# Macaron block on one core: the first feed-forward re-sequenced (four early chunks, work moved between GpSimd and VectorE), statistics per tile, affine step in PSUM

**Profile.** One profiled execution on the slowest core, in us unless ns is written; L12 is line 12 of the kernel. 1 busy time (PEld: TensorE's weight loads), 2 busy tenths in 40 slices (PEclk: granted clock), 3 DMA queues, 4 the chain that ended last, 5 costly groups with the idle time before them and its releaser, 6 DMA issues.

```text
span 210.1 us, 2831 instructions
## 1 busy us (share of the span) xinstructions
PE 197.5 (94%) x968; PEld 161.3 (77%) x968; DVE 143.4 (68%) x319; ACT 96.7 (46%) x192; POOL 55.4 (26%) x46
## 2 busy tenths in 40 slices
PE   7797489999999999899899999999999999999994
PEld 2585358788888878788688888778888888888883
DVE  3689999975769875699778697874765433344522
ACT  2464237479147655348769841252555300234300
POOL 3799564700567800019800000101000000000000
PEclk9999669999999999999999999999999999999999
DMA  6961000070000002000020000000000011000011
GB/s 179 387 208 50 0 3 0 10 317 3 0 0 0 0 3 50 0 0 2 0 53 0 2 3 0 0 0 2 3 0 0 0 52 37 14 0 0 3 50 50
DMA packets 4653, 7.78 MB, mean 37 GB/s; under 512 B 800, under 2 KB 2976, under 8 KB 4384
## 3 DMA queue, kind: packets, MB, share of 16 engines
q1 hardware_dynamic: 4208, 7.21, 10.2%
q10 hardware_dynamic: 432, 0.39, 0.7%
HBM read 6.03 MB, written 1.05 MB: 34 GB/s over the span
## 4 chain that ended last, share of the span: by engine, by line
PE 77%; DVE 15%; issue 3%; DMA 2%; POOL 1%; ACT 1%; SPq 0%; DVEq 0%
PE ring L882 46%; PE acc L882 28%; DVE hidden_T L729 4%; DMA w_raw<-w_in 2%; DVE w_split L634 2%; DVE gated L723 2%; DVE normed_T L756 1%; DVE bn L655 1%; DVE normed L673 1%; PE acc L918 1%; PE acc L985 1%; DVE residual L794 1%; DVE residual L796 1%; POOL w_split L447 1%; DVE affine_T L742 1%
## 5 line engine op out<-in xcount | busy, mean ns | idle before, releaser
L882 PE MATMUL ring<-normed_T,w_split 128*128 128x512 f32 (+1 forms) x396 | 94.1, 395 | 5.3 <-DVE gated L723 4.9
L882 PEld LDWEIGHTS ring<-normed_T,w_split 128*128 128x128 f32 x396 | 73.1, 192 | 21.6 <-DVE gated L723 6.1
L882 PE MATMUL acc<-w_split,hidden_T 128*128 128x512 f32 (+1 forms) x256 | 45.9, 339 | 0.0
L514 ACT ACTIVATE gated<-ring 128x512 f32<-128x512 f32 (+1 forms) x44 | 24.3, 558 | 46.2 <-PE ring L882 45.2
L723 DVE TENSOR_TENSOR gated<-gated,ring 128x512 f32<-128x512 f32 (+1 forms) x44 | 27.7, 634 | 24.3 <-PE ring L882 21.8
L882 PEld LDWEIGHTS acc<-w_split,hidden_T 128*128 128x128 f32 x256 | 39.5, 188 | 6.0
L729 DVE TENSOR_TENSOR hidden_T<-gated,hidden_T 128x512 fp32r<-128x512 f32 x36 | 28.7, 798 | 5.2 <-ACT hidden_T L521 4.9
L521 ACT ACTIVATE hidden_T<-gated 128x512 fp32r<-128x512 f32 x36 | 22.6, 627 | 17.5 <-DVE gated L723 16.9
L794 DVE TENSOR_TENSOR residual<-residual,acc 128x256 f32<-128x256 f32 x24 | 10.1, 419 | 20.1 <-PE acc L882 20.1
L419 POOL TENSOR_TENSOR rstd<-var_eps,minus_half 128x4 f32<-128x4 f32 x5 | 5.2, 1045 | 39.3 <-DVE var_eps L664 39.3
L882 PE MATMUL acc<-proj_split,hidden_T 128*128 128x512 f32 x64 | 13.1, 348 | 0.3 <-DVE hidden_T L852 0.2
(11 more groups left out here) (77 smaller groups left out, 192.1 us busy)
## 6 DMA issues: line engine op xcount, KB each, us to landing
w_raw<-w_in SPq DMA_DIRECT2D x8, 256.0 KB, 4.8
w_raw<-expand_in SPq DMA_DIRECT2D x1, 1152.0 KB, 5.1
w_raw<-w_in SPq DMA_DIRECT2D x1, 1024.0 KB, 7.2
out<-residual SPq DMA_DIRECT2D x8, 128.0 KB, 1.7
residual<-x_in SPq DMA_DIRECT2D x6, 128.0 KB, 6.6
w_raw<-proj_in SPq DMA_DIRECT2D x1, 512.0 KB, 6.7
normed<-normed SPq DMA_DIRECT2D x4, 128.0 KB, 2.2
residual<-x_in ACTq DMA_DIRECT2D x2, 128.0 KB, 3.0
```

What stands on the lines that cost most here:

```text
L514: nc.scalar.activation(gated[:, n % GATE_BUFS, 0:w], ring_bank(s)[:, 0:w], ACT.Silu if s[0] == "up" else ACT.Gelu).then_inc(act_ready, 1)
L882: return nc.tensor.matmul(out, stationary, moving, start=start, stop=stop)
```

**Starting point.**

| what | before |
| --- | --- |
| median of 3 runs (lowest to highest) | 212.81 us (212.47 to 213.4) |
| the profiled execution | 212.27 us |
| its span in the profile | 210.1 us |
| mean granted TensorE clock | 0.984 |
| PE busy | 197.5 us, 94% of the span |
| DVE busy | 143.4 us, 68% |
| ACT busy | 96.7 us, 46% |
| POOL busy | 55.4 us, 26% |

**Task.**

```python
x = x + 0.5 * ffn(layernorm(x), W1, W2, W3)        # x: (2, 512, 256)
x = x + attn(layernorm(x), gamma, beta, expand, project, pos_mult)   # attn adds its own input as well
x = x + 0.5 * ffn(layernorm(x), W1, W2, W3)

def ffn(x, W1, W2, W3):                             # H = 1024
    hidden = silu(x @ W1.T) * (x @ W3.T)
    hidden = fwht(hidden)                           # Walsh-Hadamard over H, scaled by 1/sqrt(H)
    return hidden @ W2.T

def attn(x, gamma, beta, expand, project, pos_mult):
    h = layernorm(x) * gamma + beta
    query, key, linear, pre_gelu = split(h @ expand.T)     # 32, 32, 512, 512 columns
    geglu = linear * gelu(pre_gelu)
    local, value = geglu[..., :256], geglu[..., 256:]
    scores = query @ key.T / sqrt(32) + causal_mask_with_slope(softplus(pos_mult))
    attn = softmax(scores) @ value
    return x + concat([local, attn]) @ project.T
```

**Patch.**

- Steps: three of the second batch row's up chunks now precede the had steps, and a fourth stands between them (EARLY is 4, was 1); two spare hidden slots lie in the buffer that held raw weights. The transposes "t" of the attention's first row stand together; scores, qk rows, loc, av and val of the attention are re-ordered.
- The first W1/W3 chunk is loaded in two halves on two queues; the identity matrix is made on GpSimd and not loaded; the Hadamard matrix is loaded later. The first two up chunks are computed in column halves, both left halves first.
- W1/W3 low parts of chunks 0 to 2 are made on VectorE, those of 3 to 7 on GpSimd. The first two stages of W2's mixing stay on GpSimd in pieces of 256 columns, interleaved with those splits; the third stage and W2's low parts move to VectorE, after the last up chunk of the first row.
- The gated product of the first six up chunks is written to PSUM (banks 2 and 3 of acc) and not to SBUF.
- Statistics of attention and second feed-forward are taken tile by tile after each residual sum; only the variance step remains at the end.
- The affine step (gamma, beta) writes its result into the free half of the PSUM bank it reads from.
- VectorE takes the had and pt evictions ahead of the pending low part of a gate, ScalarE likewise; softmax scaling of row 0 is delayed and interleaved.

```diff
@@ -38,10 +38,12 @@
 EPS = 1e-5
 SCALE = float(QK) ** -0.5
 MASKED = 3.0e38
-HIDDEN_SLOTS = NC + 1
+EARLY = 4
+HIDDEN_SLOTS = NC + EARLY - 1
 GATE_BUFS = 3
-POOL_W13_SPLITS = 2
-WARM_UP, WARM_UP_AFTER_T = 10, 2
+DVE_W13_SPLITS = 3
+PSUM_PRODUCTS = 6
...
@@ -82,17 +84,19 @@
 
     def first_ffn():
         up, t = [tiles("up", 0, b, NC) for b in range(B)], [tiles("t", n, 1 - n) for n in range(B)]
-        return (tiles("t", 0, 0) + up[0][:6] + t[0][:2] + up[0][6:7] + t[0][2:] + up[0][7:] + tiles("had", 0, 0)
-                + up[1][:1] + tiles("down", 0, 0) + up[1][1:4] + alternate(t[1], up[1][4:]))
+        had = tiles("had", 0, 0)
+        return (tiles("t", 0, 0) + up[0][:6] + t[0][:2] + up[0][6:7] + t[0][2:] + up[0][7:] + up[1][:EARLY - 1]
+                + had[:2] + up[1][EARLY - 1:EARLY] + had[2:] + tiles("down", 0, 0) + up[1][EARLY:6] + t[1]
+                + up[1][6:])
 
     def attention():
 
         down, t = tiles("down", 0, 1), tiles("t", 1, 1)
         loc, val, score, pt, av = ([tiles(kind, 0, b, n) for b in range(B)] for kind, n in
                                    (("loc", KD), ("val", NT), ("score", NT), ("pt", NT), ("av", KD)))
-        return ([("qk", 0, 0, 0)] + down[:3] + score[0] + down[3:]
-                + loc[0] + t + val[0][:3] + [("qk", 0, 1, 0)] + val[0][3:] + pt[0]
-                + loc[1][:1] + av[0][:1] + score[1] + av[0][1:] + loc[1][1:] + pt[1] + val[1])
+        return ([("qk", 0, 0, 0)] + down[:2] + score[0][:2] + down[2:3] + score[0][2:] + down[3:]
+                + loc[0] + t + val[0] + pt[0][:3] + [("qk", 0, 1, 0)] + pt[0][3:]
+                + loc[1][:1] + av[0][:1] + loc[1][1:] + score[1] + av[0][1:] + val[1][:2] + pt[1] + val[1][2:])
 
     def outputs():
 
...
@@ -111,17 +115,17 @@
 
 STEPS = steps()
 
-W2S_SPLITS_AFTER = {("up", 0, 0, 5): (0, 1), ("up", 0, 0, 6): (2, 3)}
+W2S_SPLITS_AFTER = {("up", 0, 0, 7): (0, 1), ("up", 0, 1, 0): (2, 3)}
 ATT_SPLITS_AFTER = {("down", 0, 0, 1): (0,), ("down", 0, 0, 2): (1, 2), ("down", 0, 0, 3): (3,),
-                    ("up", 0, 1, 1): (4,), ("up", 0, 1, 2): (5,), ("up", 0, 1, 3): (6,)}
-
-QK_ROWS_AFTER = {("down", 0, 1, 0): 0, ("pt", 0, 0, NT - 1): 1}
+                    ("up", 0, 1, 4): (4,), ("up", 0, 1, 5): (5,), ("up", 0, 1, 6): (6,)}
+
+QK_ROWS_AFTER = {("down", 0, 1, 0): 0, ("av", 0, 0, 0): 1}
 
 
 def deferred(following):
...
@@ -189,7 +193,7 @@
 
 
     _, _, b, c = s
-    return c if b == 0 else (NC if c == 0 else c - 1)
+    return c if b == 0 else (NC + c if c < EARLY else c - EARLY)
 
...
@@ -291,7 +301,22 @@
 
         def w13_split(c):
 
-            return (first_w13_lo, c + 1) if c < POOL_W13_SPLITS else (w13_lo, c - POOL_W13_SPLITS + 1)
+            return (w13_lo, c + 2) if c < DVE_W13_SPLITS else (pool_w13_lo, c - DVE_W13_SPLITS + 1)
+
+        def w13_high(c):
+
+            return w13_hi, c + 2
+
+        def w2s_piece(n):
+
+            return w2s_split, n + 1
+
+        def product_tile(s):
+
+            n = GATES[s]
+            if s[:3] == ("up", 0, 0) and s[3] < PSUM_PRODUCTS:
+                return acc[:, 2 + s[3] % 2]
+            return gated[:, n % GATE_BUFS, 0:gate_width(s)]
 
         def full_rows(which):
...
@@ -303,14 +328,22 @@
         def acc_bank(s):
             return acc[:, ACC_PLACES[s] % 4]
 
+        def affine_out(s):
+
+            return acc_bank(s)[:, D:2 * D]
+
...
@@ -373,19 +411,21 @@
 
             for t in (0, 2):
                 load_x(0, t)
-            load_w13(0)
+            sp.dma_start(w13_raw[:, 0, 0:KD * P], w13_d[0, :, 0:KD * P]).then_inc(first_w13_in[0], 16)
             load_w13(1)
+            load_w13(2)
             sp.dma_start(w2_raw[:, 0], w2_d).then_inc(w2_in, 16)
-            load_w13(2)
             load_w13(3)
             for t in range(NT):
                 load_x(1, t)
+            sp.dma_start(const[:, P:2 * P + 2], const_d[:, P:2 * P + 2]).then_inc(const_in, 16)
             sp.dma_start(gb[:], gb_d).then_inc(gb_in, 16)
             sp.dma_start(pos[:, 0:1], pos_d.to_broadcast([P, 1])).then_inc(pos_in, 16)
             for c in range(4, NC):
                 load_w13(c)
 
-            sp.wait_ge(w2s_split, 4)
+            for n in range(NC * D // SPLIT):
+                sp.wait_ge(*w2s_piece(n))
             sp.dma_start(att_raw[:, 0:KD * EXPAND_COLS], expand_d).then_inc(expand_in, 16)
             sp.dma_start(att_raw[:, KD * EXPAND_COLS:KD * EXPAND_COLS + EXP // P * D], proj_d).then_inc(proj_in, 16)
...
@@ -405,6 +445,10 @@
         def _(pool):
             nc.gpsimd.memset(minus_half[:], -0.5).then_inc(half_ready, 1)
             nc.gpsimd.memset(warm[:], 0.0).then_inc(warm_ready, 1)
+            nc.gpsimd.memset(ident, 1.0).then_inc(ident_set, 1)
+            pool.wait_ge(ident_set, 1)
+            nc.gpsimd.affine_select(out=ident, in_=ident, compare_op=ALU.is_equal, fill=0.0, base=0,
+                                    pattern=[[-1, P]], channel_multiplier=1).then_inc(ident_ready, 1)
             nc.gpsimd.iota(bias[:], pattern=[[-1, S]], base=S - P, channel_multiplier=1,
                            allow_small_or_imprecise_dtypes=True).then_inc(rel_ready, 1)
             pool.wait_ge(half_ready, 1)
...
@@ -442,28 +486,37 @@
                 c = slice(2 * pair, 2 * pair + 2)
                 pool.wait_ge(var_ready, pair + 1)
                 nc.gpsimd.tensor_tensor(rstd[:, c], ve[:, c], minus_half[:, 0:2], ALU.pow).then_inc(rstd_ready, 1)
-            for n in range(POOL_W13_SPLITS):
-                pool.wait_ge(w13_hi, n + 1)
-                nc.gpsimd.tensor_tensor(W13[:, n, 1], w13_raw[:, n], W13[:, n, 0].bitcast(F32),
-                                        ALU.subtract).then_inc(first_w13_lo, 1)
+            def split_w13(c):
+                pool.wait_ge(*w13_high(c))
+                nc.gpsimd.tensor_tensor(W13[:, c, 1], w13_raw[:, c % 4], W13[:, c, 0].bitcast(F32),
+                                        ALU.subtract).then_inc(pool_w13_lo, 1)
+
+            def chunk(half, c):
+                return w2_raw[:, half, c * D:(c + 1) * D]
+
+            def butterfly(stage, c):
+
+                h, half = 1 << stage, stage % 2
+                nc.gpsimd.tensor_tensor(chunk(1 - half, c), chunk(half, c), chunk(half, c + h), ALU.add)\
+                    .then_inc(w2_mixed, 1)
+                nc.gpsimd.tensor_tensor(chunk(1 - half, c + h), chunk(half, c), chunk(half, c + h), ALU.subtract)\
+                    .then_inc(w2_mixed, 1)
 
             pool.wait_ge(w2_in, 16)
-            for stage in range(3):
-                h = 1 << stage
-                src = w2_raw[:, stage % 2].rearrange("p (g two r) -> p g two r", two=2, r=h * D)
-                dst = w2_raw[:, 1 - stage % 2].rearrange("p (g two r) -> p g two r", two=2, r=h * D)
-                if stage:
-                    pool.wait_ge(w2_mixed, 2 * stage)
-                nc.gpsimd.tensor_tensor(dst[:, :, 0], src[:, :, 0], src[:, :, 1], ALU.add).then_inc(w2_mixed, 1)
-                nc.gpsimd.tensor_tensor(dst[:, :, 1], src[:, :, 0], src[:, :, 1], ALU.subtract).then_inc(w2_mixed, 1)
-                if stage == 1:
-                    reciprocal_roots("ffn0", 1)
-            for n in range(NC * D // SPLIT):
-                pool.wait_ge(w2s_hi, n + 1)
-                r = slice(n * SPLIT, (n + 1) * SPLIT)
-                nc.gpsimd.tensor_tensor(w2s[:, 1, r], w2_raw[:, 1, r], w2s[:, 0, r].bitcast(F32),
-                                        ALU.subtract).then_inc(w2s_split, 1)
-
+            split_w13(3)
+            butterfly(0, 0)
+            split_w13(4)
+            butterfly(0, 2)
+            split_w13(5)
+            reciprocal_roots("ffn0", 1)
+            split_w13(6)
+            pool.wait_ge(normed_ready, NORMED[("t", 0, 1, NT - 1)] + 1)
+            split_w13(7)
+            butterfly(0, 4)
+            butterfly(0, 6)
+            pool.wait_ge(w2_mixed, NC)
+            for c in (0, 1, 4, 5):
+                butterfly(1, c)
             pool.wait_ge(rel_ready, 1)
             pool.wait_ge(pos_slope, 3)
             nc.gpsimd.tensor_scalar(bias[:], bias[:], pos[:, 5:6], None, ALU.mult).then_inc(rel_ready, 1)
...
@@ -518,8 +576,7 @@
                 n = GATES[s]
                 act.wait_ge(gate_ready, n + 1)
                 gate_dst_free(act, s)
-                nc.scalar.activation(gate_dst(s, 0), gated[:, n % GATE_BUFS, 0:gate_width(s)], ACT.Copy)\
-                    .then_inc(gate_hi, 1)
+                nc.scalar.activation(gate_dst(s, 0), product_tile(s), ACT.Copy).then_inc(gate_hi, 1)
 
             def qk_high(b):
...
                             c = slice(k * P, (k + 1) * P)
-                            nc.scalar.activation(hfull[:, 0, c], acc_bank(s)[:, c], ACT.Identity, scale=gb[:, k:k + 1],
+                            nc.scalar.activation(affine_out(s)[:, c], acc_bank(s)[:, c], ACT.Identity, scale=gb[:, k:k + 1],
                                                  bias=gb[:, KD + k:KD + k + 1]).then_inc(affine_even, 1)
```

(238 more changed lines are left out.)

80 lines of the change are left out of this document (45 added, 35 removed).

**Estimate beforehand.** TensorE was taken to bound the kernel, so only its waits and slow running could go: 7.4 us in the first feed-forward, about 0.8 in the attention, the start even; 8.2 us less gives 204.6 us, between 202.8 and 208.0 us.

**After the run.** Faster: a run takes 3.7% less time than it did.

| what | before | after |
| --- | --- | --- |
| median | 212.64 us (211.42 to 213.4, 4 runs) | 204.62 us (204.51 to 204.84, 4 runs) |
| the profiled execution | 212.27 us | 204.56 us |
| its span | 210.1 us | 202.8 us |
| PE busy | 197.5 us | 194.5 us, 96% |
| mean granted TensorE clock | 0.984 | 1.0 |

The ratio is 0.9629, with a 95% interval of 0.9582 to 0.9676: the change takes 8.0 us off.

The account below looks back on a forecast made before the run.

Parts of the forecast that it names:

- The wait of 4.19 us, the one of 0.75 us and the half clock: First feed-forward: both waits for VectorE vanish and the clock does not fall, 4.19 + 0.75 + (5.49 - 3.02) = 7.4 us.
- GpSimd should keep ahead: First feed-forward: GpSimd splits chunks 3 to 7 at 1.30 us each, between butterflies; TensorE takes 3.02 us per chunk.
- Five splits off VectorE: First feed-forward: the change takes five weight-chunk splits, 2.85 us during W2 mixing, off VectorE; no separate gain given.
- three more up chunks ahead of the W2 products: First feed-forward: the change puts three more up chunks in front of the W2 product; no separate size given.
- the slower case: GpSimd feeds a chunk or W2 late; TensorE waits four or more us, then half clock; about 214 us, slower 0.03.
- the products in PSUM: First feed-forward: gated product in PSUM spares VectorE operations with two SBUF operands; no separate size given.
- The attention: Attention: statistics per tile and the affine step in PSUM take most of 0.56 + 0.60 us, about 0.8 us.
- The start: First chunk: loading and computing in halves, with more weight loads, costs about what its earlier start gives.
- main term: First feed-forward: TensorE's two waits and the slow matmuls go, 7.4 us of the 8.2 us total.

**Why the prediction was right, and where it was not.**

The main cause. The kernel went from 212.64 to 204.62 us mainly because TensorE no longer waits 4.19 and 0.75 us for VectorE in the first feed-forward and no longer runs the twelve matmuls behind the first wait at the lower clock (5.49 us instead of 3.02 us): 7.4 us together. VectorE was late because GpSimd held it up. Before the change GpSimd mixed W2 in instructions of 1024 columns, 2.4 to 2.85 us each, while VectorE had to split W1/W3 chunks and gates. Each of VectorE's 512-column operations with both operands in SBUF that met a mixing instruction ended about 0.55 us behind it. It is seen in the ends of the rows (start, duration) of the kernel before, first GpSimd, then VectorE:

```profile
15.60 2.75 POOL L457 TENSOR_TENSOR w_raw<-w_raw 128x1024 f32<-128x1024 f32 x1
18.30 2.82 POOL L458 TENSOR_TENSOR w_raw<-w_raw 128x1024 f32<-128x1024 f32 x1
...
16.00 0.67 DVE L723 TENSOR_TENSOR gated<-gated,ring 128x512 f32<-128x512 f32 x1
16.60 2.30 DVE L729 TENSOR_TENSOR hidden_T<-gated,hidden_T 128x512 fp32r<-128x512 f32 x1
18.82 2.85 DVE L634 TENSOR_TENSOR w_split<-w_raw,w_split 128x512 fp32r<-128x512 f32 x1
```

GpSimd's instructions end at 18.35 and 21.12 us, VectorE's at 18.90 and 21.67 us, both 0.55 us behind; the operation at 16.00 us, with one operand in PSUM, takes its usual 0.67 us in the middle of it. The Trainium skill, "SBUF — State Buffer", section "SBUF: two separate sides", calls the ports that VectorE and GpSimd share an exclusive lock that the first to start keeps for its whole instruction; a VectorE operation with two SBUF inputs takes part in it when the GpSimd instruction reads SBUF, as the mixing does. These rows agree, by the 0.55 us. Beside GpSimd's reciprocal roots of four elements per partition (an instruction of 1.02 us) the trace does not agree: the same kind of VectorE operation took its usual 0.68 us there and ended 0.10 us behind (rows in the last section). The measurement decides, and the reading here rests on the mixing instructions only.

Two runs separate this from the rival that VectorE simply had too much to do. With the mixing left out of the kernel before, and nothing taken off VectorE, the kernel took 203.81 us, the long splits took 0.69 us, and TensorE passed its first six chunks without a wait. With the mixing kept, but in instructions of 256 columns, no split took over 1.23 us and the wait of 4.19 us went as well. So the contention is the cause of that wait, and not VectorE's amount of work. The second run still took 211.07 us: GpSimd came late to the reciprocal roots that the second batch row's normalisation needs, and TensorE waited 1.28, 0.32 and 1.55 us and then again took 5.49 us for twelve matmuls.

The wait of 4.19 us, the one of 0.75 us and the half clock: right. The prediction expected 7.4 us from these, the clock included. The stretch up to the attention's loc products (its first large products) became 5.55 us shorter in idle time and 2.41 us shorter in busy time; the main part of the latter is what twelve matmuls had lost (5.49 us at a granted clock near 0.5, which is the 1.2 GHz level, beside 3.02 us at full clock, 2.4 GHz). The clock was low after a wait of 4.19 us before the change, after 3.37 us in the changed kernel with one early chunk (granted 0.66 between 35 and 40 us), and, with the short mixing pieces, after three waits of 1.28, 0.32 and 1.55 us with only four transposes between them (0.50 between 30 and 35 us). It was not low after a single wait of 1.76 us, with the products in SBUF.

"GpSimd should keep ahead": right. It splits chunk 7 by 23.88 us, and TensorE reaches that chunk at 28.69 us:

```profile
22.59 1.29 POOL L491 TENSOR_TENSOR w_split<-raw,w_split 128x512 fp32r<-128x512 f32 x1 [1.89 <-DVE normed L745]
```

"Five splits off VectorE" is only one side of the exchange: the splits of chunks 0 and 1 came to VectorE in return, and so did W2's last mixing stage and low parts. VectorE's busy time fell all the same, from 143.4 to 137.2 us.

What the prediction did not price is that moving W2's mixing behind the splits delays W2, and that three more up chunks ahead of the W2 products are needed to cover this. They were named, but no term stood for them. With one early chunk in place of four, the changed kernel took 212.23 us, as long as the kernel before: 3.4 and 1.5 us of waiting for W2, and lost clock. The mechanism of the slower case, W2 late and the clock low behind it, is real, and in this kernel the early chunks keep it away. Likewise the products in PSUM are worth 1.9 us here (206.53 us without them, beside 204.66 us): with the products in SBUF, three more of GpSimd's mixing pieces grow from 0.74 to 1.18 us, and its last weight split comes 0.7 us later, as it waits for VectorE's normalisation.

The attention, 0.8 us to be gained from two waits of 0.56 and 0.60 us: wrong in sign. The first, of a score product for a residual sum, went. The second has a successor of 0.48 us (a transpose of the probabilities waits until VectorE has made the low part of an earlier one), and the output section became 1.38 us longer, so about 0.7 us were lost in all. Whether the first wait went by the statistics or by the new order of the steps was not run apart. The step that failed is that statistics tile by tile cost nothing where they stand. They put about 0.6 us of VectorE work between one residual sum and the next in a section where TensorE waits for the bank that the sum frees, or for a transposed tile behind it. In the changed kernel, VectorE and then TensorE:

```profile
127.21 0.43 DVE L760 BATCH_NORM_STATS2 bn<-residual 128x6 f32<-128x256 f32 x1
127.67 0.18 DVE L762 BATCH_NORM_AGGREGATE mean_var<-bn 128x2 f32<-128x6 f32 x1
...
128.08 0.41 DVE L879 TENSOR_TENSOR residual<-residual,acc 128x256 f32<-128x256 f32 x1
128.52 0.42 DVE L881 TENSOR_TENSOR residual<-residual,acc 128x256 f32<-128x256 f32 x1
...
129.00 0.44 PE L1023 MATMUL acc<-const,normed 128*128 128x128 f32 x2 [0.81 <-DVE residual L881]
...
132.29 3.91 PE L990 MATMUL ring<-normed_T,w_split 128*128 128x512 f32 x16 [0.53 <-DVE normed_T L839]
```

With the second row's statistics behind its last sum the kernel took 203.12 us, 1.5 us less, and the section took 17.41 us, nearly as before the change (17.29 us). These statistics are not needed until the second feed-forward's third chunk, so taking them early had nothing to win.

The start, counted as zero: right, it is about 0.1 us better. TensorE begins 0.72 us sooner, but four transposes that stood ahead of the first chunk now stand behind its first half (0.35 us), and two chunks are computed in halves. The sixth chunk ends at 25.28 us (9.81 + 15.47). With the mixing left out of the kernel before it ended at 25.46 us (8.72 + 16.74), after a start 0.08 us later than in the kernel before.

So the forecast of 204.6 us stands on a main term that is right and on smaller ones that cancel, which is luck. Up to the loc products 8.7 us were gained: 7.4 us, the 0.56 us of the score product, 0.1 us at the start, and a wait of 0.38 us that a W2 product had for a PSUM bank, less the new wait of 0.28 us. Some 0.5 us of the 8.7 are not assigned. From there on 1.3 us were lost where a small gain was counted. The whole gain lies ahead of the loc products, nearly all of it in the first feed-forward; the statistics in the output section took part of it back.

What part of the gain each moved piece of work has by itself, the five weight splits above all, was not run apart; the runs show the contention, the early chunks, the products in PSUM and the second batch row's statistics in the output section.

**What to carry to other kernels.**

When a VectorE operation takes three or four times its usual duration, compare where it ends with where GpSimd's instruction ends; if it ends just behind (0.55 us in the rows above), move work so that the two do not meet, put one operand in PSUM, or shorten GpSimd's instructions, and check who then waits for GpSimd: shortening alone made the kernel before only 0.5% faster. Do not read VectorE's busy share as work: with the mixing left out it fell from 143.4 to 132.7 us with the same instructions. Work moved off one engine makes a later product late: count when that product is ready and put independent TensorE work in front of it, or the wait only changes place. Spread side work over gaps only where the engine has gaps and somebody needs the result; between two steps that free PSUM banks, 2.4 us of statistics (four tiles of 0.61 us) cost 1.5 us here.

**What the runs showed of the hardware that was not expected.**

The contention works both ways: GpSimd's 256-column additions took 0.74 us alone and 1.18 us when a two-operand VectorE operation came between. With the gated products in SBUF the mixing ended at 34.8 us, in the changed kernel at 32.8 us; 1.3 us of this are the longer pieces.

It is not limited to VectorE operations with two SBUF operands. Even one of four elements per partition took 0.96 us beside GpSimd, where it takes 0.17 us alone:

```profile
17.38 0.96 DVE L736 TENSOR_SCALAR var_eps<-mean_var 128x4 f32<-128x4 f32 x1
...
17.01 1.30 POOL L491 TENSOR_TENSOR w_split<-raw,w_split 128x512 fp32r<-128x512 f32 x1
```

It has one SBUF operand only, and it ends at 18.34 us, when GpSimd's instruction ends (18.31 us); the bn_stats operations just before it run beside the same kind of GpSimd work at their usual speed. The normalisation, which has one full-width operand too, took 3.00 us for its four instructions beside mixing in short pieces and 1.37 us with GpSimd at rest.

Nor does every GpSimd instruction hold VectorE. In the kernel before, a subtraction with both operands in SBUF took its usual 0.68 us and ended at 24.67 us, although GpSimd's reciprocal roots of four elements per partition ran until 24.57 us:

```profile
23.99 0.68 DVE L729 TENSOR_TENSOR hidden_T<-gated,hidden_T 128x512 fp32r<-128x512 f32 x1
...
23.55 1.02 POOL L419 TENSOR_TENSOR rstd<-var_eps,minus_half 128x4 f32<-128x4 f32 x1 [2.43 <-DVE var_eps L664]
```

Had it waited for the end of that instruction as the others did, it would have ended at about 25.1 us. The run with the products in SBUF shows the same: 0.68 us, from 19.49 to 20.17 us, beside reciprocal roots from 19.06 to 20.08 us. Why is not shown.
